# Halo attention on one core: sums of the weights by an addition on VectorE ahead of half as many products with ones

### Which function is being tuned?

```python
q = einsum('bchw,oc->bohw', gn(x), q_weight)          # 8 heads of 32, blocks of 8x8 queries
kv = einsum('bchw,oc->bohw', gn(x), kv_weight)        # padded by 3, windows of 14x14 per block
attn = einsum('bnqd,bnkd->bnqk', q, k) * 32**-0.5 + rel_h + rel_w
out = einsum('bnqk,bnkd->bnqd', softmax(attn), v)
return x + out
```

### Which lines change?

VectorE adds the two tiles' weights of a block into `psum`, after the step's first maxima and in front of its tasks; TensorE multiplies that sum by `ones` one step later, right behind the scores. `prob` gets a second buffer, and to make room the raw segments of `x` get one buffer instead of two and the ring of the first statistics five places instead of six. The window waits for the products with ones instead of all products. ScalarE's exponentials wait for the addition that last read their buffer.

```diff
-NSTAT = 6
+NSTAT = 5
...
         vt = sb("vt", [P, TILES, CH], F32)
-        prob = sb("prob", [P, GROUPS, GH, 2, NQ], F32)
-        xraw = sb("xraw", [P, 2, HALVES, ROWPX], F32)
+        prob = sb("prob", [P, 2, GROUPS, GH, 2, NQ], F32)
+
+        psum = sb("psum", [P, GROUPS, GH, NQ], F32)
+        xraw = sb("xraw", [P, HALVES, ROWPX], F32)
...
         exp_done = sem("exp_done")
-        pv_done = sem("pv_done")
+        summed = sem("summed")
+        ones_done = sem("ones_done")
+        passed_act = sem("passed_act")
         mx_done = sem("mx_done")
...
                 for t in range(NB):
-                    u, far = t + 3, t + 5
+                    u, far = t + 3, t + 4
                     if t <= STATS:
...
         @block.tensor
         def _(pe):
             pe.sem_inc(st_done, 1)
+            pe.sem_inc(ones_done, HEAD)
...
                 for blk, c0, n in spans:
-                    for kind in range(2):
-                        for h in range(GH):
-                            col = 256 * kind + P * g + NQ * (blk % 2)
-                            o = pvb[blk // 2 % 2][DH * h:DH * h + DH, col:col + n]
-                            v = vt[:, m, DH * (GH * g + h):DH * (GH * g + h) + DH] if kind == 0 else ones[:]
-                            mm = nc.tensor.matmul(o, v, prob[:, g, h].rearrange("p r q -> p (r q)")[:, c0:c0 + n],
-                                                  start=(blk == m and m % 2 == 0 and g == 0 and kind == 0),
-                                                  stop=False, skip_group_check=True)
-                mm.then_inc(pv_done, 1)
+                    for h in range(GH):
+                        col = P * g + NQ * (blk % 2)
+                        nc.tensor.matmul(pvb[blk // 2 % 2][DH * h:DH * h + DH, col:col + n],
+                                         vt[:, m, DH * (GH * g + h):DH * (GH * g + h) + DH],
+                                         prob[:, (t + m) % 2, g, h].rearrange("p r q -> p (r q)")[:, c0:c0 + n],
+                                         start=(blk == m and m % 2 == 0 and g == 0), stop=False, skip_group_check=True)
+
+            def total(blk, number):
+
+                pe.wait_ge(summed, number + (HEAD + 1))
+                for g in range(GROUPS):
+                    for h in range(GH):
+                        col = 256 + P * g + NQ * (blk % 2)
+                        mm = nc.tensor.matmul(pvb[blk // 2 % 2][DH * h:DH * h + DH, col:col + NQ], ones[:],
+                                              psum[:, g, h, :], start=False, stop=False, skip_group_check=True)
+                mm.then_inc(ones_done, 1)
...
                 w0 = pe.snap(b * (NB * WINDOWS))
+                a0 = pe.snap(b * (NB * NB))
                 x0 = pe.snap(b * (NB + 1))
...
                         scores(t, s)
+                        if s >= 2:
+                            total(s - 2, a0 + (NB * t + s - 2))
                         for ahead, unit in units(s, False):
...
                             weigh(t, s, g, s0 + (STEPS * t + 2 * s + g), w0 + WINDOWS * t)
+                    total(NB - 1, a0 + (NB * t + NB - 1))
...
-            def expo(m, g, number):
+            def expo(t, m, g, number, sums):
+                if g == 0:
+                    act.wait_ge(summed, sums)
+                    act.sem_inc(passed_act, 1)
                 act.wait_ge(st_done, number + 2)
...
                 r0, n = halves[0][0], len(halves)
-                nc.scalar.activation(prob[:, g, :, r0:r0 + n, :],
+                nc.scalar.activation(prob[:, (t + m) % 2, g, :, r0:r0 + n, :],
                                      stb[g][:].rearrange("p (h r q) -> p h r q", h=GH, r=2)[:, :, r0:r0 + n, :],
...
                 s0 = act.snap(b * (NB * STEPS))
+                a0 = act.snap(b * (NB * NB))
                 n0 = act.snap(b * (32 * NB))
...
                         for g in range(GROUPS):
-                            expo(s, g, s0 + (STEPS * t + 2 * s + g))
+                            expo(t, s, g, s0 + (STEPS * t + 2 * s + g), a0 + (NB * t + max(s - 1, 0) + HEAD))
                         for item in PLANS[t][s]:
...
             dve.sem_inc(win_done, HEAD)
+            dve.sem_inc(summed, HEAD)
             dve.wait_ge(w_in, 64)
...
+            def add(t, blk, number, done):
+                dve.wait_ge(ones_done, number + HEAD)
+                dve.sem_inc(passed_dve, 1)
+                dve.wait_ge(exp_done, done)
+                nc.vector.tensor_tensor(psum[:].rearrange("p g h q -> p (g h) q"),
+                                        prob[:, (t + blk) % 2, :, :, 1, :].rearrange("p g h q -> p (g h) q"),
+                                        prob[:, (t + blk + 1) % 2, :, :, 0, :].rearrange("p g h q -> p (g h) q"),
+                                        ALU.add).then_inc(summed, 1)
+
             def window(w, number, done, steps):
...
                 dve.sem_inc(passed_dve, 1)
-                dve.wait_ge(pv_done, done)
+                dve.wait_ge(ones_done, done)
                 bank = pvb[w % 2]
...
                 s0 = dve.snap(b * (NB * STEPS))
+                a0 = dve.snap(b * (NB * NB))
                 m0 = dve.snap(b * (NB * 2 * NB))
...
                             maxima((t + ahead) % NB, unit, m0 + (24 * t + 24 * ahead + unit))
+                        if s:
+                            add(t, s - 1, a0 + (NB * t + s - 1), s0 + (STEPS * t + 2 * s + 2 + HEAD))
                         if t == STATS and s == 2:
...
                             w = (s - 3) // 2
-                            window(w, w0 + (WINDOWS * t + w), s0 + (STEPS * t + 2 * s), d0 + (WINDOWS * t + w))
+                            window(w, w0 + (WINDOWS * t + w), a0 + (NB * t + 2 * w + 2 + HEAD), d0 + (WINDOWS * t + w))
                     w = WINDOWS - 1
-                    window(w, w0 + (WINDOWS * t + w), s0 + (STEPS * t + STEPS), d0 + (WINDOWS * t + w))
+                    window(w, w0 + (WINDOWS * t + w), a0 + (NB * t + 2 * w + 2 + HEAD), d0 + (WINDOWS * t + w))
```

More of the change, by code:

```diff
@@ L174, in build @@
         rraw = vt[0:96].rearrange("p m c -> p (m c)")[:, 3 * HALVES * CH:3 * HALVES * CH + 4 * BLOCK * DH]
-        rtmp = prob[0:96].rearrange("p g h r q -> p (g h r q)")[:, 0:4 * BLOCK * DH]
+        rtmp = prob[0:96].rearrange("p a g h r q -> p (a g h r q)")[:, 0:4 * BLOCK * DH]
         qflat = qs[:].rearrange("p a h c -> p (a h c)").bitcast(F32)
         ROWS8 = HALVES * ROWPX
-        chunk = [xraw[:, k] for k in range(2)]
+        chunk = [xraw[:]]
         chunk += [qflat[:, ROWS8 * k:ROWS8 * k + ROWS8].rearrange("p (h c) -> p h c", h=HALVES)
-                  for k in range(NSTAT - 2)]
+                  for k in range(NSTAT - 1)]
         q_mem = nc.dram_tensor("q_mem", (GROUPS, P, 2, NB * NQ), F16).ap()
@@ L426, in load_seg @@
             def load_seg(b, u):
-                dst, done = xraw[:, u % 2], x_in[u % 2]
+                dst, done = xraw, x_in[u % 2]
                 def rows(at_row, row, n):
@@ L450, in normalise @@
                 r0, rows = (HALO, HALO) if u == EDGE else (0, BLOCK)
-                raw = xedge if u == EDGE else xraw[:, u % 2]
+                raw = xedge if u == EDGE else xraw
                 padded = xn[:, 0:rows, :].rearrange("p r (m c) -> p r m c", c=BLOCK)
@@ L480, in _ @@
             load_seg(0, 0)
-            load_seg(0, 1)
             load_stage(0, 0)
@@ L486, in _ @@
             normalise(EDGE)
[L487 to L495, removed]
+            for u in range(3):
+                pool.wait_ge(x_in[u % 2], (u // 2 + 1) * XIN)
+                normalise(u)
+                load_seg(0, u + 1)
             with pool.Fori(0, IMGS) as b:
@@ L549, in _ @@
             pool.wait_ge(stage_in, XIN * (IMGS * NB + 2))
-            pool.wait_ge(x_in[0], XIN * (IMGS * NB // 2 + 3))
+            pool.wait_ge(x_in[0], XIN * (IMGS * NB // 2 + 2))
             pool.wait_ge(x_in[1], XIN * (IMGS * NB // 2 + 2))
```

### Where does the old version spend its time?

The page is one execution under the profiler, slowest core; times in us unless marked ns, Lnnn a source line. Parts: engine busy times, 40 slices in busy tenths (PEclk is TensorE's granted clock), DMA queues, the critical chain, the costliest instruction groups (busy, mean ns, idle before and its releaser), DMA issues. The chain is left out here.

```text
span 5700.9 us, 299194 instructions
## 1 busy us (share of the span) xinstructions
PE 4932.4 (87%) x125629; PEld 3455.2 (61%) x125629; DVE 3491.4 (61%) x6214; ACT 2448.1 (43%) x5048; POOL 2342.4 (41%) x2822
## 2 busy tenths in 40 slices
PE   3898888988888888888888888898888888988887
PEld 1666656666666666666666666666666665666665
DVE  3566656666566665666656665566656665556665
ACT  1444444444444444444444444444444444444443
POOL 4334334444334343444334444434343434334443
PEclk8999999999999999999999999999999999999999
DMA  6556455555556554555555555555555555555555
GB/s 210 151 167 171 141 153 165 168 160 157 153 153 174 157 163 141 172 162 169 152 149 168 172 151 162 154 163 169 154 164 146 169 160 151 154 158 169 171 149 148
DMA packets 438447, 915.17 MB, mean 161 GB/s; under 512 B 72538, under 2 KB 282402, under 8 KB 436802
## 3 DMA queue, kind: packets, MB, share of 16 engines
q1 hardware_dynamic: 336610, 587.43, 36.0%
q0 software_dynamic: 100448, 307.89, 17.6%
HBM read 573.87 MB, written 321.20 MB: 157 GB/s over the span
## 5 line engine op out<-in xcount | busy, mean ns | idle before, releaser
L860 ACT ACTIVATE prob<-stb 128x512 f32<-128x512 f32 (+1 forms) x2496 | 1277.5, 562 | 1943.9 <-PE stb L700 1941.4
L1012 DVE TENSOR_REDUCE nm<-mxb 128x2 f32<-128x448 f32 x2324 | 1355.8, 616 | 448.9 <-PE mxb L679 446.9
L531 POOL TENSOR_TENSOR ostage<-osc,ostage 128x256 f32<-128x256 f32 x576 | 419.2, 729 | 2334.6 <-DVE osc L1024 2332.3
L718 PE MATMUL pvb<-prob,ones 128*32 128x64 f32 (+1 forms) x27648 | 1073.7, 239 | 102.5 <-issue 102.3
L718 PE MATMUL pvb<-prob,vt 128*32 128x64 f32 (+1 forms) x27648 | 1097.7, 243 | 70.9 <-issue 60.0
L1020 DVE RECIPROCAL rr<-pvb 128x256 f32<-128x256 f32 x576 | 1005.7, 1746 | 49.8 <-DVEq L994 19.4
L679 PE MATMUL mxb<-ks,qs 128*64 128x256 f16 x9296 | 785.5, 280 | 220.5 <-DVE nm L1012 177.6
L700 PE MATMUL stb<-qs,ks 128*64 128x128 f16 (+1 forms) x19968 | 786.7, 221 | 116.0 <-issue 115.9
L718 PEld LDWEIGHTS pvb<-prob,vt 128*32 128x32 f32 x27648 | 687.2, 112 | 287.9 <-issue 237.3
L700 PEld LDWEIGHTS stb<-qs,ks 128*64 128x64 f16 x19968 | 580.6, 111 | 396.0 <-issue 373.0
L718 PEld LDWEIGHTS pvb<-prob,ones 128*32 128x32 f32 x27648 | 740.5, 111 | 109.5 <-issue 108.6
(11 more groups left out here) (62 smaller groups left out, 4474.1 us busy)
## 6 DMA issues: line engine op xcount, KB each, us to landing
ks<-k_mem SPq DMA_DIRECT2D x588, 208.0 KB, 4.0
qs<-q_mem SPq DMA_DIRECT2D x582, 192.0 KB, 4.8
k_mem<-knat SPq DMA_DIRECT2D x196, 416.0 KB
ostage<-in_x POOLq DMA_DIRECT2D x392, 192.0 KB
q_mem<-qnat SPq DMA_DIRECT2D x196, 384.0 KB, 2.7
b_mem<-qnat SPq DMA_DIRECT2D x194, 384.0 KB, 4.3
schunk<-in_x POOLq DMA_DIRECT2D x384, 192.0 KB
out_x<-ostage POOLq DMA_DIRECT2D x384, 192.0 KB, 2.8
```

The lines of the kernel that those rows point to most:

```text
L531: nc.gpsimd.tensor_tensor(here, osc[:, w % 2], here, ALU.add).then_inc(res_done, 1)
L718: mm = nc.tensor.matmul(o, v, prob[:, g, h].rearrange("p r q -> p (r q)")[:, c0:c0 + n], start=(blk == m and m % 2 == 0 and g == 0 and kin ...
L860: nc.scalar.activation(prob[:, g, :, r0:r0 + n, :], stb[g][:].rearrange("p (h r q) -> p h r q", h=GH, r=2)[:, :, r0:r0 + n, :], ACT.Exp).t ...
L1012: nc.vector.tensor_reduce(nm[:, m // 6, 2 * g:2 * g + 2, m % 6], windows, axis=AX.XY, op=ALU.max, negate=True).then_inc(max_done, 1)
```

### How long did it take before?

| | |
|---|---|
| time, median of 3 runs | 5713.83 us (5702.54 to 5724.72) |
| the profiled execution: time / span | 5702.48 us / 5700.9 us |
| granted TensorE clock, mean | 0.973 |
| TensorE products / weight loads, busy | 4932.4 us (87%) / 3455.2 us (61%) |
| VectorE busy | 3491.4 us (61%) |
| ScalarE busy | 2448.1 us (43%) |
| GpSimd busy | 2342.4 us (41%) |

### What was expected?

TensorE was taken to set the pace where the change acts, though not everywhere alone, with VectorE nearly full in late steps. The sum 5714 - 160 + 60, a little off for coupling, gave 5630 us, range 5530 to 5740 us.

### Faster or slower?

The edit saved 1.2% of the run time.

The changed kernel takes 5650.75 us (median of four runs, 5641.79 to 5655.83) beside 5719.27 us for the kernel before (5702.54 to 5736.69); the ratio is 0.9881, with a 95% interval of 0.9864 to 0.9899. The profiled execution took 5648.54 us, its span is 5647.0 us, and the granted TensorE clock is 0.974 on the mean (0.973 before).

A forecast was written before the change was run, and what follows sets the result against it.

The forecast's parts named there:

- 1,152 x 0.215 = 248 us of TensorE: TensorE's dropped products with ones on 128 columns: 1,152 batches of eight, 2.6 us per row, about 0.2 us per step.
- 0.05 to 0.1 us for the changeover: New group of products behind each step's scores, with its own wait: 60 to 115 us in all.
- 0.65 us for each: VectorE's 1,152 additions of 512 elements: 750 us in all, free in early steps, not in late ones.
- Steps 8 to 12 therefore gain nothing and may lose some 0.5 us per row: Late steps, where VectorE is nearly full: 50 us lost in all, partly absorbed by emptier steps beside them.
- The single raw buffer and the shorter ring in the prologue should cost little: Buffers cut to make room: little cost claimed, no size given.
- The strongest way to the other side: Five full steps of a row: additions wholly on the path, 168 us more, 5880 us; slower by over 0.5% had chance 0.19.
- a gain of 160 us against a loss of 60: Whole kernel: terms of the sum 5714 - 160 + 60; TensorE's gain after the changeover was put at 135 to 190 us.

### Why was the prediction right in the total and wrong in the terms?

The main cause of the measured 1.2% (5719.27 to 5650.75 us): TensorE gets 9,216 products and 9,216 weight loads fewer, and in the steps that are dense with small instructions it had been standing still for want of instructions. Its idle time that nothing in the profile releases ("issue") fell from 424.5 to 243.1 us. Two kernels show it. In one, the changed kernel does its odd steps' products with the values in two halves, so that it has as many instructions as the old kernel and its columns stay as they are: it took 5789.35 us, 1.3% more than the kernel before (5725.05 us in the same series), with 426.7 us of that idle time. In the other, the old kernel does the even steps' two products with ones as one of twice the width, which takes away instructions and no column: it took 5577.91 us, 2.1% less than unchanged (5694.53 us in the same series). Against the gain stand the additions and the later group of products, 1.3% together, after what the saved columns give back.

- "1,152 x 0.215 = 248 us of TensorE", the gain by 1,152 batches of 128 columns that go: this step failed. It took columns for what TensorE pays. They are that where nothing else holds TensorE up: with half the columns in these products, and all instructions kept, the shortest step 7 of the old kernel fell from 3.85 to 3.64 us. But by the same count that kernel should have been 121 us faster and was 29 us faster (ratio 0.9943). The dense steps 2 to 5, where the gain was put at 0.2 us each, gave 2.58 us per row, three times that, and 1.76 us of it are idle time that nothing releases.
- "0.05 to 0.1 us for the changeover" of the new group: too small. Two batches need 0.22 us; between scores and maxima they take 0.36 us and lengthen the scores by 0.10 us, so 0.24 us extra, and what an odd step saves at its weighted products (1.01 to 0.57 us) is spent. With the group moved ahead of the scores the shortest step 7 fell from 3.90 to 3.64 us, though the kernel was no faster (5650.76 us, 0.9904 of the kernel before in its series, where the change has 0.9881), since TensorE then waited 197.5 us for sums instead of 114.6.
- "0.65 us for each" of VectorE's additions: 0.77 us on the mean, 0.68 at the median.
- "Steps 8 to 12 therefore gain nothing and may lose some 0.5 us per row": the direction held, the size and the place did not. These steps lost 2.42 us per row, 232 us in all where 50 were forecast. The two full steps 9 and 10, which were to take 9.3 us instead of 8.7, stayed as they were, 8.82 us on the mean before and 8.86 after: VectorE had time to spare in step 9 (0.91 us on the mean, 0.37 after), and step 10 pushed its last eviction into step 11, where VectorE had been waiting for TensorE; TensorE's waits for maxima did not grow (177.6 and 173.2 us). Most of the loss is in the last step of a row, 3.41 to 5.31 us: its last sum has nothing behind which to hide, and TensorE stands 1.19 us for it, beside a second group of products with ones. Yet with that addition two maxima earlier, the step took 4.30 us and the kernel still 5648.75 (0.992): 0.53 us per row came back in the next row's first three steps, with a new wait for its first sum, and 0.41 us in the four behind them. So the wait is real, but its removal by itself brought nothing.
- "The single raw buffer and the shorter ring in the prologue should cost little": right for the prologue, the time ahead of the first row is 147.8 us before and 147.3 after. What the single buffer costs within the rows was not measured by itself.
- The strongest way to the other side, additions whole on the path of five full steps, 3.25 us per row, with a gain of only 1.5 us in the others (it counts seven; there are eight): the loss came to three quarters of that, 2.42 us in steps 8 to 12, though most of it by the wait at the row's end. What the rival had wrong is the gain: the eight steps ahead of them gave 2.97 us per row.

So the total owes much to luck. The forecast set a gain of 160 us against a loss of 60. In the profiled executions steps 0 to 5 gave 304 us, 169 of them idle time for want of instructions in steps 2 to 5, which the sum does not have, and steps 6 to 12 cost 251 us. Both terms were far too small, their difference came out near, and the forecast of 5630 us is within 21 us. The profile ahead of the change would have shown the supply: 162 us of "issue" before the products that the change thins out, 116 us before the scores, and stops in the middle of a run of like products.

What stays open: why shorter waits elsewhere (at the row's end, in the undisturbed steps) do not shorten the row, and what makes steps 6 and 8 longer after the change (0.38 and 0.43 us per row). The changed kernel and the two with the last addition earlier or the group with ones earlier have the same number of TensorE instructions and took 57.03 to 57.13 us per row, though single steps differ by a microsecond. That the supply sets the row's pace in part would explain it; no run changed the supply itself.

### What carries over to other kernels?

Count TensorE's instructions as well as its columns: in a stretch of small products that runs short of instructions, one of twice the width for two can save time though no column goes (here 2.1%). Look for "issue" idle time inside runs of like products, and test by joining or splitting products with the columns kept. When a sum moves to another engine, place its last use of a loop turn too: the one at the end has no later work to hide behind (1.19 us of wait per row here, though its removal alone did not shorten the kernel).

### What did the runs show of the hardware?

- TensorE's instructions come in packets of 16,384 bytes (240 to 243 products and weight loads to a packet in four kernels), and a stall of TensorE without a releaser typically ends 1.43 us after one has landed (1.27 to 1.66 us for the middle eight in ten, kernel before). The Trainium skill, in Runtime: NRT & Kernel Launch, section on instruction fetch mechanics, says that the instruction memory is refilled in blocks of 16 KiB by a queue that the sequencer drives; the packets agree. It also calls the fetch hidden behind the pace of issue; here the measurement differs, with 336 such stalls of over 0.4 us, 458 us in all, in the kernel before.
- Addition of two SBUF operands of 512 elements on VectorE: 682 ns on the mean where GpSimd computed nothing meanwhile (891 of 1,152), 1068 ns where it did (261), up to 2237 ns, worked out from the overlap of the instructions' times.
- A long stall can be followed by a lower granted clock: after the idle 3.12 us that ended at 2998.72 us, the window from 2998.50 to 3003.40 us was granted 0.65 of 2.4 GHz, so part of it ran at 1.2 GHz. The means are 0.973 before and 0.974 after, 0.976 in the changed kernel with the old number of instructions, which is slower, and 0.975 in the old kernel with joined products, which is faster: the clock is not the cause of these differences.
